# Cross-attention row maxima: two key pieces of one query tile are reduced together, with a difference from TensorE, its positive part from ScalarE, and one add-and-maximum on VectorE

## What was changed

For the last query tile (`PAIR_TILE`, the fourth of a block) of every head, in the rounds from the third on (14 of 16), the first two pieces of 512 keys, A and B, no longer have a reduction each. TensorE makes A in a bank of `m_ps` as before. In a bank of the score ring it makes B - A, as two accumulated matmuls, the second with a negated copy of the keys. ScalarE writes max(B - A, 0) to `excess`, and VectorE takes A + max(B - A, 0), which is max(A, B), and its maximum over the row in one `tensor_tensor_reduce`. A round of maxima then has 48 units in place of 52, and four differences. The ring of scores counts the differences too. GpSimd makes the negated keys once, in the first round, and fills the unused column of `part_max`. The diff is cut to its core: semaphore counts that only follow the new numbering are left out.

```diff
 UNITS = max_units()
 FLAT = [unit for slot in UNITS for unit in slot]
 FIRST = [sum(len(slot) for slot in UNITS[:k]) for k in range(STEPS + 1)]
+FIRST_PAIRED = 2
+PAIR = -1
+PAIR_TILE = QT - 1
+PAIR_SLOT = {2: 1, 5: 0, 9: 3, 12: 2}
+DIFF_SLOT = {0: 2, 3: 5, 7: 9, 11: 12}
...
+def paired_units():
+
+    lists = []
+    for half in range(2):
+        mine = []
+        for pair in range(HG // 2):
+            mine += [(2 * pair + half, t, c) for t in range(QT) for c in range(0 if t != PAIR_TILE else 2, WIDE)] + [(2 * pair + half, None, WIDE)]
+        lists.append(mine)
+    slots = []
+    for k in range(STEPS):
+        paired = PAIR_SLOT.get(k)
+        order = (1, 0, 1, 0) if paired is None else (1, 0, 1, None) if paired % 2 else (None, 0, 1, 0)
+        last = max(n for n, half in enumerate(order) if half is not None)
+        slots.append([None if half is None else (paired, PAIR_TILE, PAIR) if paired is not None and n == last else lists[half].pop(0)
+                      for n, half in enumerate(order)])
+    assert not lists[0] and not lists[1]
+    return slots
+
+
+PAIRED = paired_units()
+FLAT_PAIRED = [unit for slot in PAIRED for unit in slot if unit]
+NMAX_PAIRED = len(FLAT_PAIRED)
...
+    for unit in PAIRED[slot]:
+        js.append(None if unit is None else j)
+        j += unit is not None
+    return target, js
+
+
+def diff_of(r, k):
+
+    target, slot = slot_of(r, k)
+    if FIRST_PAIRED <= target < ROUNDS and slot in DIFF_SLOT:
+        return target, PAIR_SLOT[DIFF_SLOT[slot]]
+    return None
...
+SCORE_USE = score_uses()
+DIFF_NUMBER = {use: n for n, use in enumerate(use for use in SCORE_USE if use[0] == "diff")}
...
+        keys_negated = area.place("keys_negated", [P, PAIRS, BANK], FP16)
+        excess = [area.place(f"excess{i}", [P, BANK]) for i in range(2)]
...
             if r == ROUNDS - 1:
                 return last_banks[(k * HG + h) % LB]
-            return s_ps[((r * STEPS + k) * HG + h) % SB]
+            return s_ps[SCORE_USE[r, k, h] % SB]
...
         @block.gpsimd
@@ -1241,10 +1332,16 @@
             for r in range(ROUNDS):
                 if r + 2 < ROUNDS:
                     splits.split(pool, (r + 2) // GROUPS * QT, (r + 2) % GROUPS, r + 2)
+                if r == 0:
+                    for a in range(0, PAIRS, 2):
+                        nc.gpsimd.tensor_scalar(keys_negated[:, a:a + 2, :], key_feats[:, a:a + 2, 0:BANK], -1.0, None, ALU.mult).then_inc(negated, 1)
                 if r:
                     residual(r - 1)
                 if r + 1 < ROUNDS:
                     finish_max(r + 1)
+                if r < 2:
+                    pool.wait_ge(neg_ready, r + 1)
+                    nc.gpsimd.memset(part_max[r][:, PAIR_TILE, :, 1:2], MASKED).then_inc(pairs_padded, 1)
                 if 2 <= r < 10:
                     quantise_weights(r - 2)
...
+            def relu(r, h):
+
+                use = SCORE_USE["diff", r, h]
+                n = DIFF_NUMBER["diff", r, h]
+                act.wait_ge(scores_ready, use + 1)
+                if n >= 2:
+                    act.wait_ge(max_read, pair_done[n - 2])
+                nc.scalar.activation(excess[n % 2][:], s_ps[use % SB][:], ACT.Relu).then_inc(exps_done, 1)
...
                     for h in range(HG):
-                        act.wait_ge(scores_ready, n * HG + h + 1)
+                        act.wait_ge(scores_ready, SCORE_USE[r, k, h] + 1)
                         nc.scalar.activation(probs[n % 2][0:keys, h, :], score_bank(r, k, h)[0:keys, :], ACT.Exp,
                                              scale=1.0 / GAIN).then_inc(exps_done, 1)
+                    if diff_of(r, k):
+                        relu(*diff_of(r, k))
...
         def _(dve):
             def maxes(js, r):
                 for j in js:
-                    h, t, c = FLAT[j]
+                    if j is None:
+                        continue
+                    h, t, c = unit_at(r, j)
                     bank, parts = m_ps[ring.bank("max", r, j)], part_max[r % 2]
-                    dve.wait_ge(max_mm, r * NMAX + j + 1)
+                    dve.wait_ge(max_mm, maxes_before(r, j) + 1)
                     if j == 0 and r >= 2:
                         dve.wait_ge(neg_ready, r - 1)
-                    if c < WIDE:
+                    if c == PAIR:
+                        over = excess[DIFF_NUMBER["diff", r, h] % 2]
+                        dve.wait_ge(exps_done, SCORE_USE["diff", r, h] + 1)
+                        nc.vector.tensor_tensor_reduce(over[:], bank[:], over[:], 1.0, MASKED, ALU.add, ALU.max, parts[:, t, h, 0:1]).then_inc(max_read, 1)
+                    elif c < WIDE:
                         nc.vector.tensor_reduce(parts[:, t, h, c:c + 1], bank[:], AX.X, ALU.max).then_inc(max_read, 1)
                     else:
                         nc.vector.tensor_reduce(parts[:, :, h, c], bank[:, 0:QT * TAIL].rearrange("p (t n) -> p t n", t=QT), AX.X, ALU.max).then_inc(max_read, 1)
...
-                dve.wait_ge(max_read, (r + 1) * NMAX)
+                dve.wait_ge(max_read, maxes_before(r + 1))
+                if r >= FIRST_PAIRED:
+                    dve.wait_ge(pairs_padded, r % 2 + 1)
...
                 for j in js:
-                    h, t, c = FLAT[j]
+                    if j is None:
+                        continue
+                    h, t, c = unit_at(r, j)
                     half = slice(h % 2 * HALF_ROWS, h % 2 * HALF_ROWS + C_ROW)
                     bank, pair = slot("max", r, j), (r % GROUPS * HG + h) // 2
+                    if c == PAIR:
+                        c = 0
                     if c < WIDE:
...
+            def difference(r, h):
+
+                use, pair = SCORE_USE["diff", r, h], (r % GROUPS * HG + h) // 2
+                half = slice(h % 2 * HALF_ROWS, h % 2 * HALF_ROWS + C_ROW)
+                queries = q_feats[r % GROUPS][half, h // 2, PAIR_TILE * P:(PAIR_TILE + 1) * P]
+                pe.wait_ge(negated, PAIRS // 2)
+                pe.wait_ge(exps_done, use + 1 - SB)
+                nc.tensor.matmul(s_ps[use % SB][:], queries, key_feats[half, pair, BANK:2 * BANK], start=True, stop=False)
+                nc.tensor.matmul(s_ps[use % SB][:], queries, keys_negated[half, pair, :], start=False, stop=True).then_inc(scores_ready, 1)
...
                     for h in range(HG):
                         score(r, k, h)
                         maxes(js[h:h + 1], target)
                         if h == 1:
                             earlier(r, k, 0)
+                    if diff_of(r, k):
+                        difference(*diff_of(r, k))
```

More of the change, by code:

```diff
@@ L988 @@
 FIRST = [sum(len(slot) for slot in UNITS[:k]) for k in range(STEPS + 1)]
-def units_of(r, k):
[L993 to L996, removed]
+FIRST_PAIRED = 2
[3 more added lines that the diff above has]
+DIFF_SLOT = {0: 2, 3: 5, 7: 9, 11: 12}
+NPAIR = len(PAIR_SLOT)
+def paired_units():
[14 more added lines that the diff above has]
+    return slots
@@ new lines, with maxes_in, unit_at, maxes_before @@
+PAIRED = paired_units()
+FLAT_PAIRED = [unit for slot in PAIRED for unit in slot if unit]
+NMAX_PAIRED = len(FLAT_PAIRED)
+def maxes_in(r):
+    return NMAX_PAIRED if r >= FIRST_PAIRED else NMAX
+def unit_at(r, j):
+    return (FLAT_PAIRED if r >= FIRST_PAIRED else FLAT)[j]
+def maxes_before(r, j=0):
+    return sum(maxes_in(i) for i in range(r)) + j
+def slot_of(r, k):
+    ahead, slot = (2, k - FINISH_STEP - 1) if k > FINISH_STEP else (1, k + STEPS - 1 - FINISH_STEP)
+    return r + ahead, slot
@@ new lines, in units_of @@
+def units_of(r, k):
+    target, slot = slot_of(r, k)
+    if target >= ROUNDS:
+        return 0, [None] * HG
+    if target < FIRST_PAIRED:
+        return target, list(range(FIRST[slot], FIRST[slot + 1]))
+    j = sum(unit is not None for s in PAIRED[:slot] for unit in s)
+    js = []
+    for unit in PAIRED[slot]:
[3 more added lines that the diff above has]
+def diff_of(r, k):
+    target, slot = slot_of(r, k)
+    if FIRST_PAIRED <= target < ROUNDS and slot in DIFF_SLOT:
+        return target, PAIR_SLOT[DIFF_SLOT[slot]]
+    return None
@@ new lines, in score_uses @@
+def score_uses():
+    place, n = {}, 0
+    for r in range(ROUNDS):
+        for k in range(STEPS):
+            for h in range(HG):
+                place[r, k, h] = n
+                n += 1
+            if diff_of(r, k):
+                place[("diff",) + diff_of(r, k)] = n
+                n += 1
+    return place
+SCORE_USE = score_uses()
+DIFF_NUMBER = {use: n for n, use in enumerate(use for use in SCORE_USE if use[0] == "diff")}
+PAIR_UNIT = {(r, h): FLAT_PAIRED.index((h, PAIR_TILE, PAIR)) for r in range(FIRST_PAIRED, ROUNDS) for h in range(HG)}
@@ L1027, in __init__ @@
                 for j in js:
-                    use("max", target, j)
+                    if j is not None:
+                        use("max", target, j)
                 event = event_of(r, k)
@@ L1196, in cross_attention @@
         normal_ready = sem("normal_ready")
```

(11 more changed lines are left out.)

## The computation

```python
def _xattn(x_q, x_k, x_v, mask):      # 2048 queries, 1601 keys, D=256, H=16 heads of W=16
    q, k, v = _heads(x_q @ Wq.T + bq), _heads(x_k @ Wk.T + bk), _heads(x_v @ Wv.T + bv)
    scores = einsum('bhqw,bhkw->bhqk', q, k) / sqrt(W)
    scores = scores - 10000.0 * (1.0 - m)
    p = softmax(scores, axis=-1)      # exp(scores - max over keys) / sum
    return einsum('bhqk,bhkw->bhqw', p, v)
x = x + self_attention(layernorm(x))
x = x + _xattn(layernorm(x), ctx, ctx, mask)
x = x + feed_forward(layernorm(x))
```

## The kernel as it stood

| | |
|---|---|
| median of 3 runs | 951.49 us (950.39 to 951.82) |
| profiled execution | 950.49 us, span 948.5 us |
| mean granted clock of TensorE | 0.972 |
| PE busy | 838.0 us (88%) |
| VectorE (DVE) busy | 722.0 us (76%) |
| ScalarE (ACT) busy | 652.2 us (69%) |
| GpSimd (POOL) busy | 200.3 us (21%) |

### Its profile

The page is one execution under the profiler, slowest core; times in us unless marked ns, Lnnn a source line. Parts: engine busy times, 40 slices in busy tenths (PEclk is TensorE's granted clock), DMA queues, the critical chain, the costliest instruction groups (busy, mean ns, idle before and its releaser), DMA issues. The chain is left out here.

```text
span 948.5 us, 17927 instructions
## 1 busy us (share of the span) xinstructions
PE 838.0 (88%) x7058; PEld 369.9 (39%) x7058; DVE 722.0 (76%) x1368; ACT 652.2 (69%) x1170; POOL 200.3 (21%) x263
## 2 busy tenths in 40 slices
PE   5698988999889789999999999999999999757665
PEld 2355565556556323323222322232232222235453
DVE  2645754554443889999999999999999994759973
ACT  1122441331223399999999999999999999946786
POOL 2420223000000000032233213330101000550664
PEclk9899999999999799999999999999999999969998
DMA  8000000000000100000000000000000000000002
GB/s 286 22 23 1 1 2 1 0 1 1 1 0 1 72 19 2 2 2 1 2 2 2 2 2 2 2 2 2 2 2 2 2 2 1 2 0 1 1 12 78
DMA packets 8561, 13.29 MB, mean 14 GB/s; under 512 B 989, under 2 KB 6814, under 8 KB 8222
## 3 DMA queue, kind: packets, MB, share of 16 engines
q1 hardware_dynamic: 8334, 11.36, 3.5%
q10 hardware_dynamic: 144, 0.79, 0.3%
HBM read 9.92 MB, written 2.10 MB: 13 GB/s over the span
## 5 line engine op out<-in xcount | busy, mean ns | idle before, releaser
L1311 ACT ACTIVATE xprobs<-xs_ps 128x512 f32<-128x512 f32 x805 | 428.3, 596 | 25.5 <-PE xs_ps L1452 12.2
L1339 DVE TENSOR_REDUCE part_max<-m_ps 128x1 f32<-128x512 f32 x704 | 426.8, 680 | 12.9 <-PE m_ps L1428 10.9
L1463 PE MATMUL xo_ps<-xprobs,values_sb 128*32 128x256 f32 (+1 forms) x3328 | 269.1, 394 | 15.4 <-ACT outT L1287 6.8
L1452 PE MATMUL xs_ps<-q_feats,key_feats 52*128 52x512 f16 x805 | 242.1, 385 | 5.4 <-ACT xprobs L1311 3.9
L1428 PE MATMUL m_ps<-key_feats,q_feats 50*128 50x512 f16 x704 | 215.7, 384 | 0.0
L1463 PEld LDWEIGHTS xo_ps<-xprobs,values_sb 128*32 128x32 f32 (+1 forms) x3328 | 67.5, 108 | 153.8 <-ACT xprobs L1311 129.7
L1452 PEld LDWEIGHTS xs_ps<-q_feats,key_feats 52*128 52x128 f16 x805 | 53.3, 94 | 174.6 <-ACT xprobs L1311 140.1
L528 ACT ACTIVATE probsT<-tp 128x512 f32<-128x512 f32 (+3 forms) x43 | 23.4, 544 | 133.0 <-PE tp L928 133.0
L942 PE MATMUL o_ps<-v_sb,probsT 128*128 128x256 f32 x302 | 78.5, 386 | 3.2 <-DVE x_sb L768 3.2
L942 PEld LDWEIGHTS o_ps<-v_sb,probsT 128*128 128x128 f32 x302 | 52.9, 190 | 14.9 <-issue 6.7
L761 DVE TENSOR_REDUCE neg_row<-s_ps 128x1 f32<-128x129 f32 (+15 forms) x16 | 20.6, 1290 | 45.4 <-PE s_ps L920 45.4
(11 more groups left out here) (251 smaller groups left out, 1069.5 us busy)
## 6 DMA issues: line engine op xcount, KB each, us to landing
x_sb<-x_dram SPq DMA_DIRECT2D x4, 512.0 KB, 8.5
out_dram<-x_sb SPq DMA_DIRECT2D x8, 256.0 KB, 2.1
ctx_sb<-ctx_in_dram SPq DMA_DIRECT2D x1, 1536.0 KB
cos_sb<-cos_dram SPq DMA_DIRECT2D x4, 256.0 KB, 5.0
sin_sb<-sin_dram SPq DMA_DIRECT2D x4, 256.0 KB, 5.4
q_feats<-max_rows SPq DMA_DIRECT2D x64, 2.0 KB
w1f<-w_dram SPq DMA_DIRECT2D x1, 1024.0 KB, 5.7
w2f<-w_dram SPq DMA_DIRECT2D x1, 1024.0 KB, 7.8
```

Source lines behind the costliest of these rows:

```text
L1311: nc.scalar.activation(probs[n % 2][0:keys, h, :], score_bank(r, k, h)[0:keys, :], ACT.Exp, scale=1.0 / GAIN).then_inc(exps_done, 1)
L1339: nc.vector.tensor_reduce(parts[:, t, h, c:c + 1], bank[:], AX.X, ALU.max).then_inc(max_read, 1)
L1452: nc.tensor.matmul(score_bank(r, k, h)[0:keys, :], key_feats[half, (r % GROUPS * HG + h) // 2, k * P:k * P + keys], q_feats[r % GROUPS][ha ...
L1463: last = nc.tensor.matmul(o_ps[h * 32:(h + 1) * 32, cols], values_sb[0:keys, k, g * HG + h, :], probs[n % 2][0:keys, h, cols], start=k == ...
```

## Timing with the edit

The kernel now needs 3.0% more time.

The kernel after the change takes 979.57 us (977.71 to 981.58), beside 951.54 us before in the same comparison: a ratio of 1.0297 with a 95% interval of 1.0275 to 1.032, so it is slower by 28 us. The profiled execution took 980.1 us, with a span of 978.3 us.

What follows compares the result with a forecast made beforehand. The prediction took ScalarE to bound the cross-attention rounds, with VectorE close behind: 951.5 us before, plus 30.5 us for 56 positive parts, less 1 us from ScalarE's gaps, gives 981 us, with a range of 973 to 987 us.

Steps and rivals of the forecast that it cites:

- ScalarE sets the pace: In the cross-attention rounds of 31.17 us, ScalarE was taken as the limiting engine, with VectorE close behind.
- the 0.545 us between exponentials: Sixteen exponentials in a round run end to end in 8.79 us; their spacing was taken as ScalarE's own, not VectorE's.
- 56 positive parts at that price: Four positive parts a round on ScalarE for 14 rounds, each priced like an exponential at 0.545 us, adding 30.5 us.
- 28 exponentials late in the stage: Near the end of the rounds, with few maxima left on VectorE, they take 15.2 us, 0.543 us each, supporting ScalarE's rate.
- TensorE's added matmul fits into its waits for ScalarE: In the rounds, TensorE's net extra matmul for each positive part was said to fit into its waits, adding no time.
- The net count of one matmul: For each positive part in the rounds, TensorE was counted as getting a net one extra matmul.
- The new instruction was put at 0.74 us: VectorE's four two-input instructions a round were priced from the nearest row, an operation of the same size at 742 ns.
- VectorE's relief is worth nothing: VectorE gains about 1.9 us a round, but nothing was taken off the time because it isn't the engine that ends last.
- The 1 us taken off for ScalarE's gaps: Gaps of 0.16 us, about four a round, 9 us over 14 rounds if all closed; only 1 us was expected.

## Afterwards

### Why the time was right and its cause was not

- **The time.** 981 us were forecast, with 973 to 987 us as the range, and 979.57 us measured, against 951.54 us before. The direction and the size were right. The sum that led there priced the wrong engine, so that the number was met by luck.
- **The step that failed: ScalarE sets the pace.** The prediction took the 0.545 us between exponentials for ScalarE's own rate, and charged 56 positive parts at that price, 30.5 us. With the positive part cut to 64 of its 512 columns the kernel took 982.0 us, no less than the 979.6 us of the change; the instruction shrank from 0.61 to 0.23 us, and the exponential behind it waited 0.55 us for a score in place of 0.18 us. The 0.545 us are TensorE's pace passed on: TensorE repeats a half step, with the scores of two exponentials, every 1.11 us, and half of that is 0.555 us. ScalarE's own rate is faster: with the matmuls of the difference cut to 64 columns, a positive part at 642.58 us is followed by the next exponential at 643.06 us, 0.48 us later. The prediction backed its rate with 28 exponentials late in the stage, where VectorE is nearly free: 15.2 us, or 0.543 us each. That divides busy time by a count, and the starts lie closer there, as these two rows of the kernel before show:

```profile
793.14 4.20 ACT L1311 ACTIVATE xprobs<-xs_ps 128x512 f32<-128x512 f32 x8 [0.17 <-ACT max_rows L1278]
...
793.79 0.39 PE L1452 MATMUL xs_ps<-q_feats,key_feats 52*128 52x512 f16 x1 [0.27 <-ACT xprobs L1311]
```

Here (4.20 - 0.60) / 7 is 0.51 us from one start to the next, less than the 0.545 us of the full rounds. TensorE has no maximum matmuls left there either, and it is TensorE that waits.

- **The step that failed with it: TensorE's added matmul fits into its waits for ScalarE.** The main cause of the 28 us is the two accumulated matmuls of each difference in TensorE's queue. A half step that has them lasts 1.69 us in place of 1.11 us, and 56 x 0.58 = 32.5 us. With those matmuls alone cut to 64 columns, and ScalarE's work untouched, the kernel took 964.6 us, 15 us less; with differences and positive parts both gone and VectorE's relief kept, it took 948.1 us, 31.5 us less. The net count of one matmul was misleading too. The maximum matmul that was removed had started in the same 0.01 us as a score matmul and cost nothing: with all of them and all of VectorE's reductions back beside the differences, the kernel took 980.6 us. The two new ones follow each other, 673.18 and 673.39 us, in a stretch of their own. The Trainium skill, "TensorE: Matmul & The Clock Gate", section "Why this matters for your kernels", says that matmuls with a contraction below 128, laid on distinct row groups, run concurrently; the trace agrees, with a score and a maximum matmul both at 653.01 us. The prediction counted instructions where it had to count such places.
- **The share of ScalarE in it.** A difference also waits for an exponential to free one of the three score banks: its first matmul starts 0.14 to 0.15 us behind the end of an exponential in all 56 cases, and 0.34 to 0.38 us behind the last score, where scores follow scores by 0.23 us. That is about 0.15 us of the 0.58 us, or 8 us in all, an estimate from these distances; no run changed the number of banks.
- **What misled: the waits of the weight loads.** The chain of waits puts much idle time of the weight loads down to ScalarE's exponentials. A weight load that waits doesn't mean that the array is empty: the starts of TensorE's matmuls repeat every 1.11 us, with score, maximum and values matmuls following closely on each other. The values follow the second score by 0.30 us and the next score the values by 0.57 or 0.58 us in one half step after another, while the distance of these starts from the end of the last exponential varies between 0.03 and 0.14 us (653 to 657 us). The Trainium skill, "Perfetto Trace Analysis", section "Identifying the Most-Contended Engine", holds matmul busy time to be a poor measure of how near TensorE is to its limit, and gives the weight loads' busy time as one of two better ones. By that one TensorE had much room, 47.35 of 160 us; the runs decide, and TensorE was the engine that paid.
- **The positive parts alone.** 56 of them without the matmuls, on data that lay ready, cost 10.6 us beside the kernel with neither (958.7 and 948.1 us), 0.19 us each where 0.545 us was forecast. In the whole change this adds nothing to TensorE's part: with the positive part on 64 columns a round stays at 33.20 us.
- **VectorE.** The new instruction was put at 0.74 us and takes 0.68 us, with a short read of its accumulated result behind it. The prediction held that VectorE's relief is worth nothing. Alone it was worth 4 us (948.1 against 952.2 us, ratio 0.9957, interval 0.9942 to 0.9972), so VectorE did hold the rounds up a little: once a round, the transposes of the queries waited 0.20 us for it to free a bank, and with the relief they don't. With the differences in place it is worth nothing that can be measured: with all reductions put back the kernel took 980.6 us.
- **The sum, put right.** 952.2 us before, less 4.1 us for VectorE, is 948.1 us; with 56 x 0.58 = 32.5 us from TensorE's timeline it is 980.6 us, 1 us above what was measured. The prediction had 30.5 us for the positive parts, nothing for TensorE and nothing for VectorE. That 0.545 us lies near 0.58 us has no common cause: the one is half of TensorE's half step, the other two matmuls of about 0.21 us and a wait of about 0.15 us. The 1 us taken off for ScalarE's gaps was tested by no run.
- **What is left with short matmuls.** With the difference's matmuls on 64 columns the kernel takes 16.5 us more than with no difference and no positive part at all. The rounds, 31.95 us and 30.92 us long, have 14 x (31.95 - 30.92) = 14.4 us of them, which are the wait for the score bank ahead of the difference, the two short matmuls, and score matmuls that wait for ScalarE behind it. The rest, 118.7 in place of 116.3 us, lies behind the last copy of outT, where the mean granted clock was lower, 0.85 in place of 0.89.
- **What stays open.** No run took matmuls away from the kernel before alone, and so that TensorE set its pace is read from the trace: the even distances above, and the half step whose maximum matmuls have 65 columns, which lasts 1.02 us (600.56 to 601.58) in place of 1.11 us. VectorE's work is shorter there too. Whether a fourth score bank would take the 8 us off was not tried.

### What to carry to other kernels

Where three engines are each busy for over 95%, the even spacing on one of them can be another one's pace: look at the starts on each engine over one period, and compare the spacing with the shortest that the same instruction shows anywhere in the trace. Price an added matmul by what runs beside it: here one that shared the array with a neighbour was free, and one that needed a stretch of its own paid for its columns and for the wait until its bank was free. A change that moves work off one nearly full engine onto two others that are as full can win only the small difference between the limits, here 4 us, and pays the price of the tighter of the two. Where an instruction starts late, compare its start with the ends on the other engines: a distance that is the same in every case names what it waited for, even where the profile names nothing.

### What the runs showed of the hardware that was not expected

- The two matmuls of a difference follow each other at 0.21 us, and a score pair follows the last at 0.23 us, but the values follow either at 0.30 us. The Trainium skill, "TensorEngine Tiling (Array Packing)", section "Key Properties", states that a change of tiling mode drains TensorE. The 0.30 us ahead of the values, which use other tiles than the scores and the differences, agree with that. It comes to about 0.09 us a change (673.39 to 673.70, less the 0.21 us of a matmul), an estimate.
- A wait can hide in a distance between TensorE's starts. The 0.38 us ahead of a difference look like such a change and hold a wait for ScalarE: the profile names no releaser for the weight load there ("issue"), but the matmul starts 0.14 to 0.15 us behind the end of an exponential in all 56 cases, with 512 columns and with 64.
- ScalarE's instructions of 0.60 us can start 0.48 us apart, so a busy share by durations (153.66 of 160 us) shows an engine as full that has about a tenth of its time to spare: 4 x 0.48 = 1.92 us of exponentials in a step of 2.22 us.
- Two costs that arise side by side did not add. A round with fewer reductions and nothing else takes 30.92 us. The positive parts alone add 0.84 us to it (31.76 us), and the matmuls add 2.28 us with a short positive part and with a full one (33.20 us in both). The time with the short positive part is 2.4 us longer than with the full one all the same, 982.0 us. In the profiled executions the longer stretches lie mostly behind the full rounds: the last round took 33.0 in place of 31.8 us at a mean granted clock of 0.90 in place of 0.95, and what follows the last copy of outT took 117.9 in place of 116.3 us at 0.85 in place of 0.89. The rounds that hold the positive parts are as long in both; why the clock was lower was not looked into.
